# Moved projection starts and ends, and a merged attention over chunk means, in a four-layer kernel

## The diff under test

In chunks_in, GpSimd splits batch 0 before it makes the attention's constants; the SyncE copies of constant rows come behind batch 0, and ScalarE takes an unused square root early, before the first layer norm. In the attention over the chunk means, the division by the softmax's sum acts on the 64x256 output instead of on the 64x16x64 weights, and takes the place of a ScalarE copy; only 56 rows go to DRAM for later, and batch 0 reads its 8 rows from SBUF. For batch 0 the sum `x1 + chunks * gate` is made ahead, and the spread rows times the gate are added to it. The constants of causal_in wait for the scores. The four group loads of the causal attention's operands are spread over the last four batches, one each, and the last stores of v and of the probabilities go by ScalarE's queue. In distance_in v is stored before the parts, and in the last batch ScalarE's queue takes one of the four part tiles and the norms.

```diff
 # chunks_in
-                load_head_rows(sp, attention.wo, w["Wo_l"], wo_loaded)
...
-                attention.copy_rows(sp, attention.Q_ROWS, attention.K_ROWS, attention.ROW_STEPS)
+                load_head_rows(sp, attention.wo, w["Wo_l"], wo_loaded)
...
-                with sp.Fori(0, NB - 2) as b:
+                body(0, True)
+                attention.copy_rows(sp, attention.Q_ROWS, attention.K_ROWS, attention.ROW_STEPS)
+                with sp.Fori(1, NB - 2) as b:
...
+                split.pool_setup(pool)
+                for n in range(split.TILES):
+                    split.pool(pool, 0, n)
+                pool.wait_ge(split.ready, 2 * split.TILES)
                 constant = in_turn(pool, attention.made)
                 attention.make_rows(constant, pool)
                 attention.make_others(constant, pool)
-                split.pool_setup(pool)
-                with pool.Fori(0, NB) as b:
+                with pool.Fori(1, NB) as b:
...
                 ln.act_setup(act)
+                ln.act_ahead(act)
 # ChunkMeans
-        sp.dma_start(self.out, self.y[:, :]).then_inc(self.stored, DMA)
+        sp.dma_start(self.out[NC:], self.y[NC:, :]).then_inc(self.stored, DMA)
...
-        act.wait_ge(self.pe_done, 7)
-        act.copy(self.o[:, :], ps[0:R, 0, 0:D]).then_inc(self.act_done, 1)
...
+        dve.wait_ge(self.pe_done, 7)
         dve.wait_ge(self.dve_done, 7)
-        dve.tensor_tensor(s[:, :, :], s[:, :, :], den[:, :].unsqueeze(2).broadcast_to([R, NH, R]),
-                          ALU.mult).then_inc(self.dve_done, 1)
+        dve.tensor_tensor(self.o[:, :].rearrange("r (h e) -> r h e", e=HD), ps[0:R, 0, 0:D].rearrange("r (h e) -> r h e", e=HD),
+                          den[:, :].unsqueeze(2).broadcast_to([R, NH, HD]), ALU.mult).then_inc(self.dve_done, 1)
...
     def pe_attend(self, pe, ps):
-        pe.wait_ge(self.dve_done, 8)
+        pe.wait_ge(self.act_done, 5)
 # causal_in
-                attention.copy_rows(sp, attention.Q_ROWS, attention.K_ROWS, attention.ROW_STEPS)
...
-                    sp.wait_ge(v_copied, b * 2 + 4)
-                    sp.dma_start(token_tiles(v_out, b), ...).then_inc(v_stored, DMA)
-                    sp.wait_ge(probs_copied, b + 2)
-                    sp.dma_start(probs_out...[b], probs_t[:, :]).then_inc(probs_stored, DMA)
+                    if ahead > 0:
+                        store_v(sp, b)
+                        store_probs(sp, b)
...
                 means.store_context(sp)
-                load_context(0)
+                sp.sem_inc(context_loaded, DMA)
                 sums(0, True)
-                with sp.Fori(0, NB - 2) as b:
+                attention.copy_rows(sp, attention.Q_ROWS, attention.K_ROWS, attention.ROW_STEPS)
+                with sp.Fori(0, NB - 4) as b:
                     body(b, 2)
-                body(NB - 2, 1, (0, 1))
-                body(NB - 1, 0)
-                attention.load_first(sp, (2, 3), q_out, k_out, v_out)
+                for g, ahead in enumerate((2, 2, 1, 0)):
+                    body(NB - 4 + g, ahead, (g,))
...
+                pool.wait_ge(means.dve_done, 5)
                 constant = in_turn(pool, attention.made)
...
+                def first_sums():
+                    halves = [slice(2 * j, 2 * j + 2) for j in range(2)]
+                    for j, half in enumerate(halves):
+                        dve.wait_ge(spread, j + 1)
+                        dve.tensor_tensor(x[:, half, :], ps[:, 6 + j].rearrange("p (i d) -> p i d", d=D), gate[:, half, :],
+                                          ALU.mult).then_inc(sum_ready, 1)
+                    for j, half in enumerate(halves):
+                        dve.wait_ge(sum_ready, j + 1)
+                        dve.tensor_tensor(x[:, half, :], x[:, half, :], part[:, half, :], ALU.add).then_inc(x_ready, 1)
...
-                sums(0)
+                dve.wait_ge(loaded, LOADS * DMA)
+                dve.tensor_tensor(part[:, :, :], chunks[:, :, :], gate[:, :, :], ALU.mult).then_inc(gated, 1)
+                dve.wait_ge(gated, 1)
+                dve.tensor_tensor(part[:, :, :], part[:, :, :], x1[:, :, :], ALU.add).then_inc(gated, 1)
+                means.dve_attend(dve, ps)
+                dve.wait_ge(gated, 2)
+                first_sums()
...
-                    pe.wait_ge(loaded, (b + 1) * LOADS * DMA)
+                    if isinstance(b, int) and b == 0:
+                        pe.wait_ge(means.dve_done, 9)
+                        rows = means.y[0:NC, :]
+                    else:
+                        pe.wait_ge(context_loaded, (b + 1) * DMA)
+                        rows = context[:, :]
 # distance_in
+                    sp.wait_ge(v_copied, b * 2 + 4)
+                    sp.dma_start(token_tiles(v_out, b), ...).then_inc(v_stored, DMA)
                     for n in range(split.TILES):
-                        split.sp(sp, b, n, slot)
+                        if ahead > 0 or n != 2:
+                            split.sp(sp, b, n, slot)
...
+                    if ahead > 0:
+                        store_norms(sp, b)
...
+                    if not more:
+                        split.sp(act, b, 2, slot)
                     act.wait_ge(ffn_ready, b * 2 + 4)
...
+                    if not more:
+                        store_norms(act, b)
```

More of the change, by code:

```diff
@@ L2025, in act_attend, with dve_scores @@
         act.copy(self.p_t[:, :, :], ps[0:R, 4:6].rearrange("p j (h r) -> p (j h) r", r=R)).then_inc(self.act_done, 1)
-        act.wait_ge(self.pe_done, 7)
-        act.copy(self.o[:, :], ps[0:R, 0, 0:D]).then_inc(self.act_done, 1)
         act.wait_ge(self.pe_done, 8)
         act.copy(self.o_t[:, :, :], ps[:, 1, 0:DT * R].rearrange("p (m r) -> p m r", r=R)).then_inc(self.act_done, 1)
-    def dve(self, dve, ps):
-        R, s, top, den = self.ROWS, self.s, self.top, self.den
+    def dve_scores(self, dve, ps):
+        R, s, top = self.ROWS, self.s, self.top
         dve.wait_ge(self.made, self.SELECTS + 2)
@@ L2046, in dve, with dve_attend @@
                           ALU.subtract).then_inc(self.dve_done, 1)
+    def dve_attend(self, dve, ps):
+        R, s, den = self.ROWS, self.s, self.den
         dve.wait_ge(self.act_done, 5)
@@ L2095, in pe_attend @@
         last.then_inc(self.pe_done, 1)
-        pe.wait_ge(self.act_done, 7)
+        pe.wait_ge(self.dve_done, 8)
         for m in range(DT):
@@ L2099, in pe_attend @@
         last.then_inc(self.pe_done, 1)
-        pe.wait_ge(self.act_done, 8)
+        pe.wait_ge(self.act_done, 7)
         for m in range(DT):
@@ L2408, in stage_causal_in @@
         w_loaded, filled, made = (c.sem(n) for n in ("w_loaded", "filled", "made"))
-        loaded, x_stored, xn_stored, v_stored, probs_stored = (
-            c.sem(n) for n in ("loaded", "x_stored", "xn_stored", "v_stored", "probs_stored"))
+        loaded, context_loaded, x_stored, xn_stored, v_stored, probs_stored = (
+            c.sem(n) for n in ("loaded", "context_loaded", "x_stored", "xn_stored", "v_stored", "probs_stored"))
         spread, sum_ready, gated, x_ready = (c.sem(n) for n in ("context_spread", "sum_ready", "gated", "x_ready"))
@@ L2415, in stage_causal_in, with store_v, store_probs @@
             c.sem(n) for n in ("gate_step", "shifted", "gate_exp", "probs_turned", "probs_copied"))
-        W_LOADS, LOADS, FILLS, GATE = 1 + DT + HEAD_COLUMN_LOADS, 4, 3, 4
+        W_LOADS, LOADS, FILLS, GATE = 1 + DT + HEAD_COLUMN_LOADS, 3, 3, 4
+        def store_v(eng, b):
+            eng.wait_ge(v_copied, b * 2 + 4)
+            eng.dma_start(token_tiles(v_out, b), v[:, :, :, :].rearrange("p i h e -> p i (h e)")).then_inc(v_stored, DMA)
+        def store_probs(eng, b):
+            eng.wait_ge(probs_copied, b + 2)
+            eng.dma_start(probs_out.rearrange("(b e) t -> b e t", e=NE2)[b], probs_t[:, :]).then_inc(probs_stored, DMA)
         with nc.Block() as block:
@@ L2426, in load_context @@
                 def load_context(b):
-                    sp.dma_start(context[:, :], context_in[b]).then_inc(loaded, DMA)
+                    sp.dma_start(context[:, :], context_in[b]).then_inc(context_loaded, DMA)
                 def sums(b, load_next):
@@ L2459, in body @@
                         split.sp(sp, b, n)
-                    sp.wait_ge(v_copied, b * 2 + 4)
-                    sp.dma_start(token_tiles(v_out, b), v[:, :, :, :].rearrange("p i h e -> p i (h e)")).then_inc(v_stored, DMA)
-                    sp.wait_ge(probs_copied, b + 2)
-                    sp.dma_start(probs_out.rearrange("(b e) t -> b e t", e=NE2)[b], probs_t[:, :]).then_inc(probs_stored, DMA)
+                    if ahead > 0:
+                        store_v(sp, b)
+                        store_probs(sp, b)
                 means.store_context(sp)
-                load_context(0)
+                sp.sem_inc(context_loaded, DMA)
                 sums(0, True)
-                with sp.Fori(0, NB - 2) as b:
```

(42 more changed lines are left out.)

## The computation

```python
# layer 1: attention inside chunks of 64, then attention over the chunk means (8 per batch row here)
chunks = _mha_residual(chunks, Wq_l, Wk_l, Wv_l, Wo_l, NUM_HEADS)
summaries = chunks.mean(axis=2)
global_ctx = _mha_residual(summaries, Wq_g, Wk_g, Wv_g, Wo_g, NUM_HEADS)
enhanced = chunks + global_ctx[:, :, None, :]
...
x = x + s * g                      # s = enhanced, g = silu of a routed expert layer
xn = _layernorm(x, axis=-1)
# layer 2: causal attention, and the expert choice's probabilities
qkv = jnp.einsum('btd,ed->bte', x, w_qkv)
scores = jnp.einsum('ntd,ed->nte', x, gate_w); probs = jax.nn.softmax(scores, axis=-1)
# layer 3: attention by distance, and a gate
q = _heads(x @ wq.T + bq, ...)     # k, v likewise
d2 = jnp.maximum(q2[..., :, None] + k2[..., None, :] - 2.0 * qk, 1e-12)
attn = jax.nn.softmax(-jnp.sqrt(d2), axis=-1)
```

## Where the time went without the edit

| | |
|---|---|
| median of 3 runs | 3697.41 us |
| profiled execution | 3688.17 us |
| its span | 3686.5 us |
| mean granted TensorE clock | 0.943 |
| busy TensorE matmul / VectorE / ScalarE / GpSimd | 86% / 82% / 62% / 48% |
| stage chunks_in, first instruction | 1115.69 us |
| stage causal_in, first instruction | 1639.64 us |
| stage causal attention, first instruction | 1865.64 us |
| stage distance attention, first instruction | 3022.43 us |

### Its profile

The page is one execution under the profiler, slowest core; times in us unless marked ns, Lnnn a source line. Parts: engine busy times, 40 slices in busy tenths (PEclk is TensorE's granted clock), DMA queues, the critical chain, the costliest instruction groups (busy, mean ns, idle before and its releaser), DMA issues. The chain is left out here.

```text
span 3686.5 us, 57108 instructions
## 1 busy us (share of the span) xinstructions
PE 3169.9 (86%) x17181; PEld 1799.4 (49%) x17181; DVE 3029.5 (82%) x4886; ACT 2282.0 (62%) x2675; POOL 1779.5 (48%) x883
## 2 busy tenths in 40 slices
PE   7858988888897997877969999999997878888886
PEld 5522333333236886654523434389996654433432
DVE  7979999999996776865668898577776869999998
ACT  6867766666763334743436666622224659999998
POOL 0029998989983011011200000034434439999996
PEclk9979999999998998987879999999998989999999
DMA  4652323332312346855843333134334742444442
GB/s 143 269 228 99 118 103 130 150 150 113 135 49 85 120 141 165 216 142 178 256 144 75 80 74 83 47 96 89 89 76 141 226 154 94 129 131 127 129 128 88
DMA packets 313746, 478.22 MB, mean 130 GB/s; under 512 B 50839, under 2 KB 256280, under 8 KB 293134
## 3 DMA queue, kind: packets, MB, share of 16 engines
q1 hardware_dynamic: 256894, 408.82, 34.5%
q10 hardware_dynamic: 44432, 51.10, 5.0%
q0 software_dynamic: 12288, 16.79, 2.7%
HBM read 322.48 MB, written 153.91 MB: 129 GB/s over the span
## 5 line engine op out<-in xcount | busy, mean ns | idle before, releaser
L1251 PE MATMUL mamba_psum<-mamba_hc,scan_ident 128*128 128x512 f32 x1024 | 548.7, 641 | 102.3 <-DVE mamba_hc L1159 81.5
L3672 POOL TENSOR_TENSOR distance_dist<-distance_dist,distance_least_all 128x2048 f32<-128x2048 f32 x124 | 559.8, 4550 | 40.8 <-DMA distance_least_all<-distance_least_rows 40.8
L1182 DVE TENSOR_TENSOR_SCAN mamba_psum<-mamba_psum,mamba_drive 128x512 f32<-128x512 f32 x352 | 414.7, 1216 | 22.9 <-issue 10.6
L2809 DVE TENSOR_REDUCE causal_row_max<-causal_psum 128x1 f32<-128x512 f32 x512 | 333.0, 682 | 79.6 <-PE causal_psum L2879 69.9
L1251 PEld LDWEIGHTS mamba_psum<-mamba_hc,scan_ident 128*128 128x128 f32 x1024 | 172.8, 194 | 432.8 <-DVE mamba_hc L1159 277.4
L2768 ACT ACTIVATE causal_probs<-causal_psum 128x1024 f32<-128x1024 f32 x256 | 250.7, 1021 | 123.7 <-PE causal_psum L2902 123.6
L3762 DVE TENSOR_REDUCE distance_least<-distance_psum 128x2 f32<-128x1024 f32 x256 | 292.7, 1212 | 2.5 <-PE distance_psum L3852 2.4
L1102 POOL TENSOR_TENSOR mamba_drive<-late_channels,scan_b_all 128x1024 f32<-128x1024 f32 x64 | 149.8, 2354 | 247.4 <-POOLq L32 247.4
L1146 ACT ACTIVATE mamba_psum<-mamba_dt,scan_a_neg 128x512 f32<-128x512 f32 x256 | 167.4, 683 | 140.8 <-DVE mamba_hc L1159 140.3
L1146 ACT ACTIVATE mamba_psum<-late_channels,scan_a_neg 128x512 f32<-128x512 f32 x256 | 167.2, 682 | 135.5 <-DVE mamba_hc L1159 127.5
L3052 ACT ACTIVATE ffn_hidden<-experts_psum 128x512 f32<-128x512 f32 x128 | 76.5, 598 | 279.6 <-PE experts_psum L481 279.6
(11 more groups left out here) (476 smaller groups left out, 8710.6 us busy)
## 6 DMA issues: line engine op xcount, KB each, us to landing
distance_least_all<-distance_least_rows SPq DMA_DIRECT2D x32, 1024.0 KB, 4.5
scan_b_all<-bc SPq DMA_DIRECT2D x16, 1024.0 KB, 4.6
scan_c_all<-bc SPq DMA_DIRECT2D x16, 1024.0 KB, 6.6
mamba_b_all<-bc SPq DMA_DIRECT2D x16, 1024.0 KB, 5.0
mamba_c_all<-bc SPq DMA_DIRECT2D x16, 1024.0 KB, 6.9
choice_w<-L_ffn_w SPq DMA_DIRECT2D x16, 1024.0 KB, 5.1
z<-mamba_in_z SPq DMA_DIRECT2D x8, 1024.0 KB, 3.9
xc<-mamba_in_xc SPq DMA_DIRECT2D x8, 1024.0 KB, 4.9
```

The lines of the kernel that those rows point to most:

```text
L1182: dve.tensor_tensor_scan(out, bank, drive[:, n % DRIVES], 0.0, ALU.mult, ALU.add).then_inc(h_ready, 1)
L1251: pe.matmul(ps[:, Y_BANK + m % 2], ident[:, :], hc[:, n % PRODUCTS], start=False, stop=(s == DS - 1)).then_inc(y_summed, 1)
L2809: dve.reduce_max(row_max[:, g % 2, u:u + 1], ps[:, u % 2], AX.X).then_inc(a_max, 1)
L3672: pool.tensor_tensor(dist[:, g % 2, kt], dist[:, g % 2, kt], least_all[:, g % 2], ALU.subtract).then_inc(shifted, 1)
```

## On the chip

New time over old: 0.9939, so faster.

The changed kernel took 3671.7 us (median of 7 runs, 3659.6 to 3678.82) beside 3694.38 us of the kernel before (7 runs, 3685.54 to 3699.88): a ratio of 0.9939, 95% interval 0.9925 to 0.9953, so 22.7 us less, or 17 to 28. The forecast was 3670.

The account below looks back on a forecast made before the run. The prediction took engines' waits at two stage starts and two stage ends, not the steady batches, as what the change shortens. Its savings summed to 27.7 us, giving 3670 us, range 3660 to 3685.

Parts of the forecast that it names:

- The distance projections: End of that stage: SyncE's queue finishes last, at 3018.78; two queues sharing its stores were to save 2.5 us.
- the attention over the means: Start of the causal projections: shorter waits in scaling, DRAM trip and one sum, together minus 7.5 us.
- the end of the causal projections: Behind that stage's last store: spreading SyncE's load issues over four batches was to save 6 us.
- The 3 us given back: Last causal batches: spread loads delay part stores, which nearly fill the queue there; 3 us deducted from the saving.
- The 9.2: End of the causal projections: 9.2 us of SyncE load issues behind the last store, claimed to have nothing else running.
- The start of the chunk projections: Before VectorE's first split: of 11.70 us idle behind GpSimd's setup, about 1.3 stays, so minus 10.4 us.
- The table load: Start of the chunk projections, after the statistics: its 1.28 us moves into idle time, minus 1.3 us.
- the scaling off the chain: Attention over the means: transposes may start at the end of the exponential, not of the scaling, minus 2.8 us.
- the trip through DRAM: Before the spread in the causal start: TensorE idles 3.97 us; about 0.4, the residual add, stays, minus 3.5 us.
- a sum made ahead: Start of the causal projections: one of three sums over a batch goes ahead of time, estimated minus 1.2 us.
- The strongest way to the other side: GpSimd's constants hold VectorE up in both stages and group loads delay last batches, ending near 3700 us; no separate chance.

## Review

### Why the time came near the forecast, and which steps did not hold

**The main cause.** The kernel became 22.7 us faster because the starts of two stages became shorter. That of the chunk projections fell by 9.6 us (66.66 to 57.07): GpSimd splits batch 0 before it makes its constants, and weight loads and a table load left the front of the chain. That of the causal projections, which holds the attention over the chunk means, fell by 8.4 us at like clock (10.6 in the one profiled execution): a scaling, a trip through DRAM and a sum left its chain. The distance projections gave 3.4 more. That is 21.4 us, inside the 17 to 28 that the times allow. The forecast's terms sum to 27.7 us, 5.0 more than the gain. The forecast time of 3670 us came within 1.7 us of the measured 3671.7 only because it was counted from 3697.41 us, and the kernel before took 3694.38 us over the runs it was compared in. Three experiments bear it out: with the constants ahead of batch 0 again the first start took 63.16 us and the kernel 3679.57; with the attention over the means put back the second took 47.51 and the kernel 3676.94; with the end of the causal projections put back the kernel took 3671.93, as with it changed. By time alone only the first is clear of noise; in the second the interval of the ratio to the kernel before, 0.9949 to 0.9976, overlaps that of the changed kernel, 0.9925 to 0.9953, a little, and the stage's start decides.

**The step that failed: the end of the causal projections.** The forecast took 6 us for it: 9.2 us of load issues behind the last store "in which nothing else runs", less 3 given back in the batches. It measured nothing: from the first transposes to the next stage 177.6 us on average with the old end (two kernels) and 177.7 with the new one (four). The 3 us given back came out at 3.2, but not because the stores nearly fill SyncE's queue: in the last batch of the kernel before, SyncE waited 7.3 us for GpSimd's parts. The 9.2 were wrong. Something else did run in them: the stores just issued were still landing, the last one of v until 6.3 us after its issue, and the stage ends only when they have landed. With the loads moved away, SyncE waited 3.8 us for the last parts to land, and the next stage began 5.5 us after the last store's issue, instead of 10.5. And in that execution the last six part stores took 8.82 us to issue instead of 4.13, while ScalarE's queue was storing v and the probabilities. What stays is 3.1 us (47.2 to 44.1 from the last layer norm), which the batches with the spread loads use up. Putting v and the probabilities back on SyncE shortened those issues to 4.05 us, with a wait of 5.1 us for landing behind them, and left the tail at 43.51: the two stores' queue isn't the limit.

**The start of the chunk projections: right mechanism, wrong engine's row.** The forecast took 10.4 us from VectorE's idle time of 11.70 in front of its first split. VectorE isn't the engine that carries this stage; TensorE is, busy for all of the 33.81 us of a steady batch, and it used part of that wait for products that didn't need the split. Its own idle time there was 8.55 us, and in the changed order it waits elsewhere: 2.58 us for the routing and 1.54 for the next batch's layer norm, whose four normalisations took 3.37 us beside GpSimd's constants instead of 1.39. So GpSimd's constants did cost something beside batch 0's work, where the forecast had them free. The order of GpSimd's work alone was worth 6.1 us, by the run that put it back: VectorE's 11.70 returned in full, and the stage lost 6.1, of which 5.1 are TensorE's idle time. The table load, 1.3 us in the forecast, gave 1.1. The forecast's total for this start, 11.7, was 2.1 too high. It came that near only because of a gain that the forecast hadn't named, which is luck: moving the weight loads from the front of SyncE's program let the first statistics begin 2.9 us earlier, worth 1.2 to 2.9 us when it was undone.

**The attention over the means: right.** 2.8 us for the scaling off the chain, 3.5 for the trip through DRAM and 1.2 for a sum made ahead gave 7.5; put back together they cost 8.4 at like clock, of which about 1 is the scaling being slower there (2.27 us instead of 1.22, beside GpSimd's constants), so 7.4 stand against 7.5. TensorE's idle time ahead of the spread, the matmul that hands each chunk's result to its tokens, fell from 3.97 to 0.50 us, the 3.5 that was said. Holding GpSimd's constants back brought VectorE's two products ahead of the scores from 4.08 to 2.36 us, which the forecast left out. Undone alone, in one run, it made the start 0.7 us longer than the slower-clocked executions of the changed code and 2.9 longer than the faster ones.

**The distance projections.** 2.5 us forecast from two queues at the end, 3.4 measured: 1.8 at the end and 1.6 in the batches, the latter not forecast. The stage took 218.7 to 219.6 us in seven profiled executions with the new form and 222.5 in the one before, so the gain is there; neither part of it was isolated.

**The strongest way to the other side,** contention of GpSimd's constants with VectorE and the delay by the group loads, did happen, at 1.5 us (TensorE's wait for the slowed layer norm) and 3.2 us, far from the 30 us that lie between the forecast and the 3700 given for it. The two terms that fell short, by 6 us at the causal end and 2.1 at the first start, were made up only by 0.9 us each at the start of the causal projections and in the distance projections.

**What stays open.** Which part of the spread loads delays the last batch: letting them wait for one batch less took 8.3 us of SyncE's waiting away and changed nothing (134.56 us against 133.6). And up to 2 us of each start go with when the clock rises and falls, which no edit here controlled.

### What to carry to other kernels

Take the price of a wait from the engine that is busy all through the steady batches, not from the engine with the longest wait: VectorE's 11.70 us were 6.1 to the stage, because TensorE had other work for part of them. Before counting the issues behind a stage's last store as free time, look at how long that store takes to land; work that lies in its shadow can be moved, but gives back only what is longer than the landing. At a stage's start, look at what stands first in the DMA queue and in each engine's program, for loads and constants that the first batch doesn't need.

### What the runs showed of the hardware

The granted clock of TensorE rose at different times in executions of code that is the same in this stage. In the start of the causal projections, with TensorE busy for all of the stretch in both, it was 0.66 and then 1.00 in one profile (8.5 to 10.8 us and 10.8 to 13 us after the stage's first instruction) and 0.50 and then 0.70 in another, where 0.50 is 1.2 GHz and 1.00 is 2.4. Eight score products took 4.36 us in the first and 5.35 in the second, sixteen transposes behind them 1.05 us at 1.00 and 1.88 at 0.50, and the start 36.94 and 39.09 us. Of five profiled executions of this start three took 36.9 us and two 39.0 to 39.1. A comparison of one stage start between two profiles is no better than those 2 us unless the clocks are read too.

VectorE's products of two 128x1024 operands took 4.08 us for two beside GpSimd's fills and selects and 2.36 us without. The fills cost nothing: the first product, most of it beside one, took 1.23 us. The second began 0.2 us into a select of 2.09 us, took 2.94 us and ended 1.1 us after the select. The scaling of the weights, too, took 2.27 us instead of 1.22 when it met a select, and ended 1.1 us after it. The Trainium skill, page "SBUF — State Buffer", section "SBUF: two separate sides", says that VectorE and GpSimd share a pair of ports that one of them holds for a whole instruction while the other is fully blocked, and that a VectorE operation with two SBUF inputs meets this only against a GpSimd operation that reads SBUF. The trace agrees: a select reads SBUF and held the product of two SBUF operands until it had ended, and a fill, whose row shows no input, did not. Four normalisations of 128x256 took 3.37 us beside selects and fills instead of 1.39; which of the two slowed them wasn't separated.

A second queue isn't free to the first: six part stores took 3.8 to 4.1 us to issue on SyncE when it stored alone, and 6.4 to 8.8 us, in five profiled executions, while ScalarE's queue stored v and the probabilities.
